# Cross-attention scores contracted over 32 rows instead of 128 in an eight-core perceiver kernel

**Profiler page.** How to read it: one execution, slowest core, us unless ns; L and a number is a source line. 1 busy time by engine, 2 the same in 40 slices (tenths; PEclk the granted TensorE clock), 3 DMA queues, 4 the chain that set the end, 5 groups by cost and what they waited for, 6 DMA issues and landing times.

```text
span 243.0 us, 4516 instructions; the slowest of 8 cores (234.9 to 243.0 us)
## 1 busy us (share of the span) xinstructions
PE 205.7 (85%) x1755; PEld 173.6 (71%) x1755; DVE 138.7 (57%) x491; ACT 93.1 (38%) x268; POOL 20.7 (9%) x36
## 2 busy tenths in 40 slices
PE   7586589979999878798987988759999997987975
PEld 7384479867669756696866747649889895776654
DVE  5046654544552156566886578674565566777840
ACT  2034252422844012534960433006357363740412
POOL 5300100000000001003140000000000003140200
PEclk9689758999999988679999999997999999999797
DMA  5999997000000894000000000000000000000000
GB/s 102 275 277 332 334 354 259 6 0 3 0 0 22 290 356 193 0 3 0 0 0 3 4 0 3 0 0 0 4 0 3 1 0 0 3 0 3 0 3 11
DMA packets 3552, 17.26 MB, mean 71 GB/s; under 512 B 536, under 2 KB 1320, under 8 KB 2380
## 3 DMA queue, kind: packets, MB, share of 16 engines
q1 hardware_dynamic: 3292, 16.38, 20.5%
q0 software_dynamic: 240, 0.60, 0.9%
HBM read 16.91 MB, written 0.07 MB: 70 GB/s over the span
## 4 chain that ended last, share of the span: by engine, by line
PE 63%; DVE 25%; issue 4%; ACT 3%; DMA 3%; SPq 1%; DVEq 0%
PE PS L937 6%; PE PS L413 6%; PE PS L776 5%; PE PS L944 5%; PE PS L540 4%; DMA W<-in_wpack 3%; PE PS L785 3%; DVE NR L1275 2%; PE PS L594 2%; PE PS L794 2%; DVE XN L1293 2%; PE PS L401 2%; PE PS L409 2%; PE PS L396 2%; DVE ARENA L1255 2%
## 5 line engine op out<-in xcount | busy, mean ns | idle before, releaser
L1020 ACT ACTIVATE FH<-PS,W 128x128 f32<-128x128 f32 x76 | 21.3, 378 | 31.0 <-PE PS L937 29.5
L396 PE MATMUL PS<-W 128*128 128x128 f32 x186 | 25.5, 290 | 0.0
L396 PEld LDWEIGHTS PS<-W 128*128 128x128 f32 x186 | 23.4, 203 | 1.3 <-issue 1.2
L776 PE MATMUL PS<-KT,ARENA 128*128 128x257 f32 x64 | 16.1, 384 | 1.3 <-DVE ARENA L1594 1.3
L937 PE MATMUL PS<-XT,EARLY 128*128 128x128 f32 x128 | 16.9, 287 | 0.0
L1020 ACT ACTIVATE ARENA<-PS 128x256 f32<-128x256 f32 (+2 forms) x19 | 8.5, 467 | 20.4 <-PE PS L497 9.8
L401 PE MATMUL PS<-W,XN 128*128 128x128 f32 x15 | 5.2, 347 | 13.1 <-DVE XN L1293 10.4
L937 PEld LDWEIGHTS PS<-XT,EARLY 128*128 128x128 f32 x128 | 15.9, 201 | 0.0
L358 POOL TENSOR_TENSOR ARENA<-ARENA,W 128x512 f32<-128x512 f32 x6 | 6.1, 1048 | 98.8 <-ACT ARENA L1020 77.5
L944 PE MATMUL PS<-EARLY,FH 128*128 128x128 f32 x104 | 14.3, 286 | 0.0
L1020 ACT ACTIVATE ARENA<-ARENA 128x512 f32<-128x512 f32 (+1 forms) x14 | 7.9, 568 | 16.0 <-DVE ARENA L1255 7.7
(11 more groups left out here) (294 smaller groups left out, 423.1 us busy)
## 6 DMA issues: line engine op xcount, KB each, us to landing
EARLY<-in_l0f_w SPq DMA_DIRECT2D x3, 1152.0 KB, 19.4
EARLY<-in_fside SPq DMA_DIRECT2D x1, 2056.0 KB, 11.0
EARLY<-in_l1x_w SPq DMA_DIRECT2D x2, 1024.0 KB, 19.1
EARLY<-in_l2f_w SPq DMA_DIRECT2D x1, 2048.0 KB, 16.1
W<-in_wpack SPq DMA_DIRECT2D x1, 1106.0 KB, 30.3
L1FW<-in_l1f_w SPq DMA_DIRECT2D x1, 1024.0 KB, 28.0
W<-in_wpack SPq DMA_DIRECT2D x1, 598.0 KB, 7.7
RB<-in_wrows POOLq DMA_DIRECT2D x1, 576.0 KB, 11.8
```

The source lines that it names most:

```text
L396: pe.matmul(PS[:, bank, 0:P], operand, operand, start=True, stop=True)
L776: pe.matmul(PS[:, g, 0:KEYS], QB[:, b, P * g:P * g + P], KT[:, i, b, :], start=True, stop=True)\
L1020: return act.activation(o, i, fn, **k)
```

**Starting point.**

| what | value |
|---|---|
| median of 3 runs | 244.61 us |
| the profiled execution, its own time | 244.82 us |
| its span on the slowest core (all cores 234.9 to 243.0) | 243.0 us |
| TensorE matmul busy | 205.7 us (85%) |
| VectorE busy | 138.7 us (57%) |
| ScalarE busy | 93.1 us (38%) |
| chain that ended last: TensorE, VectorE, ScalarE | 63%, 25%, 3% |
| share of the chain: scores (L776), transposes of the probabilities (L785), values (L794) | 5%, 3%, 2% |
| score matmuls (L776), 64 instructions, busy | 16.1 us |

**Reference program.**

```python
q = heads(x_norm @ Wq.T + bq)          # 32 queries, 16 heads of 8
k, v = heads(context @ Wk.T), heads(context @ Wv.T)   # 257 keys
scores = einsum('bhqd,bhkd->bhqk', q, k) / sqrt(8)    # layer 2 adds a bias
out = softmax(scores) @ v              # then the output projection
```

**Change tried.** The four heads of a group lie on 32 partitions. A unit's matmul now contracts only those 32 partitions (row group g) instead of all 128, for the spread queries and the keys alike. A batch's queries are spread to 128 columns (4 places of a head in its group x 32 queries) instead of 512: column (m, q) holds the queries on the partitions of place m in each of the four groups, and the mask is the 4-column `mask4`, scaled once by VectorE. VectorE spreads batch 0 in one instruction instead of two; GpSimd's instructions for the batches 1 to 3 write a quarter of the columns. The results of the scores, their banks and the order on TensorE stay as they are.

```diff
-        QB = QB.rearrange("p (b q) -> p b q", b=B)
+        QB = QB[:, 0:B * P].rearrange("p (b q) -> p b q", b=B)
...
+        scaled_mask = SM[:, 420:424]
...
                 for b in range(1, B):
                     pool.tensor_tensor(
-                        QB[:, b, :].rearrange("p (h q) -> p h q", h=H),
-                        XQ[:, 32 * b:32 * b + 32].unsqueeze(1).broadcast_to([P, H, 32]),
-                        w("mask16").unsqueeze(2).broadcast_to([P, H, 32]), ALU.mult).then_inc(sig["x_qp"], 1)
+                        QB[:, b, :].rearrange("p (h q) -> p h q", h=HG),
+                        XQ[:, 32 * b:32 * b + 32].unsqueeze(1).broadcast_to([P, HG, 32]),
+                        scaled_mask.unsqueeze(2).broadcast_to([P, HG, 32]), ALU.mult).then_inc(sig["x_qp"], 1)
...
-                        if b == 0 and g % 2 == 0:
+                        if u == 0:
                             pe.wait_ge(*due("x_qb"))
...
-                        pe.matmul(PS[:, g, 0:KEYS], QB[:, b, P * g:P * g + P], KT[:, i, b, :], start=True, stop=True)\
+                        r = slice(32 * g, 32 * g + 32)
+                        pe.matmul(PS[:, g, 0:KEYS], QB[r, b, :], KT[r, i, b, :], start=True, stop=True)\
                             .then_inc(sig["x_scores"], 1)
...
-                act.wait_ge(sig["x_qb"], 2 * i + 2)
+                act.wait_ge(sig["x_qb"], i + 1)
...
             y_divide(2)
+            dve.wait_ge(sig["w_l0"], 16)
+            dve.tensor_scalar(scaled_mask, mask4, SCALE, None, ALU.mult).then_inc(sig["dve_ran"], 1)
+            dve.wait_ge(*due("dve_ran"))
             y_divide(3)
...
-                for half in range(2):
-                    hs = H // 2
-                    dve.scalar_tensor_tensor(
-                        out=QB[:, 0, 256 * half:256 * half + 256].rearrange("p (h q) -> p h q", h=hs),
-                        in0=PS[:, 7, 0:32].unsqueeze(1).broadcast_to([P, hs, 32]),
-                        scalar=0.0 if bq is None else bq,
-                        in1=w("mask16")[:, hs * half:hs * half + hs].unsqueeze(2).broadcast_to([P, hs, 32]),
-                        op0=ALU.add, op1=ALU.mult).then_inc(sig["x_qb"], 1)
+                dve.scalar_tensor_tensor(
+                    out=QB[:, 0, :].rearrange("p (h q) -> p h q", h=HG),
+                    in0=PS[:, 7, 0:32].unsqueeze(1).broadcast_to([P, HG, 32]),
+                    scalar=0.0 if bq is None else bq, in1=scaled_mask.unsqueeze(2).broadcast_to([P, HG, 32]),
+                    op0=ALU.add, op1=ALU.mult).then_inc(sig["x_qb"], 1)
```

**Estimate beforehand.** TensorE was taken to bound the cross attentions, narrowly ahead of VectorE. About 1.0 us saved in each, 2.0 us in both, less under 0.2 us for the scaled mask, gave 242.6 us, 80% range 240.4 to 245.4.

**Effect.** Change in run time: +4.9%.

The changed kernel takes 256.13 us (median of 4 runs, 254.91 to 258.82) against 244.52 us before in the same session: a ratio of 1.0488, 95% interval 1.0431 to 1.0545. It is slower by 4.9%. The profiled execution took 254.91 us, its slowest core spans 253.1 us (core 7, the slowest of before too, at 243.0).

What follows compares the result with a forecast made beforehand.

Steps and rivals of the forecast that it cites:

- the sum itself: Both cross attentions: about 1.0 us saved in each, 2.0 us together, less under 0.2 us for the scaled mask.
- the strongest way to the other side: First cross attention: clock stays low, its 14 us stretch by up to a third, about 249 us; slower by over 1%: 0.11.
- TensorE sets the pace by a little: Cross attentions: TensorE needs 1.71 us a pair of units, VectorE 1.55, so at most about 0.16 us can come off.
- a pair of scores takes 0.59 us by overlapping: Cross attention scores: 0.43 + 0.16 us overlapped, plus 0.16 us leaving the tiled mode; 0.75 instead of 0.87 us.
- the expected gain of the steady part: Five pairs of scores in a cross attention, each 0.75 instead of 0.87 us: about 0.6 us saved.
- the opening gains: Cross attention start: batch 0 spread estimated 0.3 us, first score 0.15 us sooner, units 4 and 5 about 0.3 us sooner.

**Why the prediction was wrong.**

The prediction was 242.6 us with 11% for slower by over 1%; the kernel takes 256.13 us, against 244.52 before.

The main cause: score matmuls on 32 rows let TensorE's granted clock fall from 2.4 to 1.2 GHz through both cross attentions, on all eight cores, and the transposes and values, which the change does not touch, slow down with the scores: four transpose instructions take 1.05 us instead of 0.44, a block of values 1.01 instead of 0.64. A pair of units takes 2.71 us instead of 1.71. With the rows put back to 128 and all else of the change kept, the kernel is where it was before (ratio 1.0009, interval 0.9964 to 1.0055); with full-row matmuls that compute nothing added between the 32-row ones, the clock stays at 1.00 and an execution took 252.76 us, less than the 254.91 us of the fastest without them. Why the chip grants less clock to work on fewer rows stays open.

- The step that failed is the sum itself: every term was taken from rows at full clock, and kept at full clock, so the loss of clock stood in it at nothing. On the slowest core it measured 6.1 us in the first cross attention (21.5 instead of 15.4) and 7.2 in the second (22.8 instead of 15.6), 13.3 together. The forecast named the clock only as the strongest way to the other side, at about 249 us, in the form that a low clock from ahead of the first cross attention would not recover within it, and would stretch it by up to a third. That form was a misreading: on that core the clock before the change was back at 1.00 from 107 us on, ahead of the first score at 113.0. In the trace of the changed kernel too it was 1.00 when the first scores ran, and fell behind them; and it fell in the second cross attention as well, where the forecast had no doubt about it at all. The two stretched by 40 and 46%. One of them alone gives 6 to 7 us, which on top of the forecast is about 249 us; two came to 13.3 us, less 3.2 elsewhere.
- That TensorE sets the pace by a little, 1.71 us a pair of units against an estimated 1.55 of VectorE, was right before the change (1.71 us measured) and is why the halved clock goes straight into the time: VectorE waits for the scores instead, up to 2.46 us at a time.
- That a pair of scores takes 0.59 us by overlapping, and another 0.16 us to leave the tiled mode (the state in which a matmul uses only a part of the array), was near: at full clock, seen in the run with full-row matmuls added, 0.63 and about 0.2 us. But 0.83 against 0.87 leaves 0.04 us a pair where the forecast had 0.12, so two thirds of the expected gain of the steady part would not have come even at full clock. The Trainium skill, "TensorEngine Tiling (Array Packing)", section "Theoretical Speedup", gives up to 4 times for a contraction of 32 rows; here four neighbouring scores took 0.72 us instead of 1.74, 2.4 times as fast, and two took 0.63 instead of 0.87, 1.4 times, leaving the mode not counted. The Trainium skill, same page, section "Key Properties", says that a change of tiling mode drains TensorE; the 0.2 us would fit such a drain, which no row here shows by itself.
- That the opening gains: the spread of batch 0 did fall from 0.88 to 0.35 us, and GpSimd's three spreads from 3.06 to 1.11 us. With 128 rows kept they brought no measurable time.

The rivals of this reading were put to the test. That a pause of 1.16 us behind four overlapped scores, in which the clock fell in the second cross attention, starts the fall: with every unit on rows 0 to 31 nothing overlaps, TensorE is busy throughout the first cross attention up to the fall, and the clock still falls to 0.50 (268.45 us). That changes into and out of the tiled mode cost the clock: the added full-row matmuls leave every one of them in place, and the clock stays. That time spent in tiled mode costs it, whatever the rows: with every unit on 64 rows, a pair of units sharing them so that its scores do not overlap, four cores of eight kept the clock and four lost it in one cross attention each, in the same execution (spans of 239.6 to 242.0 against 251.0 to 254.6 us), while on rows 0 to 31 all eight lost it in both. Between 64 and 128 rows nothing was measured.

**What to carry to other kernels.**

Before a contraction is cut to fewer rows, ask what TensorE's clock rests on in that stage: a matmul on a part of the array saved time here only where it overlapped with others (twelve score instructions one after the other took 2.83 us on 32 rows and 2.84 on 128), and it can cost the clock for all the work around it. Look at the granted clock of the stage, not only at busy shares: TensorE at 100% busy and 0.50 clock looks like a full engine. And where tiled and untiled matmuls alternate, count the price of leaving the mode (about 0.2 us here) against the gain of each short group; two overlapped scores, 0.63 us instead of 0.87, barely pay for it.

**What the runs showed of the hardware that had not been expected.**

- A TensorE that is busy without a break can lose its clock and not win it back: on the slowest core of the changed kernel, in each of the 2 us stretches between 116 and 128 us it was busy 2.00 us, at 0.50. The Trainium skill, "TensorE: Matmul & The Clock Gate", section "Part 1: The HAM clock gate", says that the gate follows how busy the engine has been; the two levels it names, 1.2 and 2.4 GHz, agree with the 0.50 and 1.00 here, but busy time as the profile counts it did not decide: the same sequence with 128 rows kept 1.00, with 32 rows 0.50. The measurement decides; here the rows in use mattered too.
- With every unit on 64 rows the same program kept or lost the clock from core to core within one execution, at a difference of 9 to 15 us in span.
- Scores in tiled mode that do not overlap cost time even at full clock: with every unit on 64 rows, on a core that kept the clock, a pair took 1.06 us against 0.87 on 128 rows, and the transposes behind it 0.59 against 0.44. Serial 32-row scores at half clock took 2.01 us a pair, no more than twice the 1.06.
